# Edge stage: half of the tiles' bias added at eviction by VectorE, statistics of the source rows by ScalarE

### What is the reference?

```python
h = jnp.maximum(_layernorm(x, axis=-1), 0.0)             # x: 100000 x 256
q = (h @ Wq + bq).reshape(n, H, D)                       # H = 4, D = 64
k = (h @ Wk + bk).reshape(n, H, D)
v = (h @ Wv + bv).reshape(n, H, D)
score = jnp.einsum('ehd,ehd->eh', q[src], k[dst]) / np.sqrt(D)
m = jax.ops.segment_max(score, dst)
a = jnp.exp(score - m[dst])
sa = a / jax.ops.segment_sum(a, dst)[dst]
rst = jax.ops.segment_sum(v[src] * sa[..., None], dst).reshape(n, HD)
skip = h @ Wskip + bskip
gate = jax.nn.sigmoid(jnp.concatenate([skip, rst, skip - rst], axis=-1) @ Wg + bg)
rst = gate * skip + (1.0 - gate) * rst
rst = _layernorm(rst) * ln_scale + ln_bias
return x + jnp.where(rst > 0, rst, prelu_alpha * rst)
```

### Which lines change?

In the edge stage, tiles 2 and 3 of each step get no bias matmuls; their projections start the accumulation. VectorE adds the bias while it moves these two tiles from PSUM to SBUF (`edge_bias_add`), each after ScalarE's copy of that half's scores; ScalarE's copies of tiles 2 and 3 go. VectorE's `bn_stats` and `bn_aggr` of the four source tiles go from step 2 on, and ScalarE computes these means and variances two steps ahead with two accumulating passes per tile (`source_mean` stores the negative mean over the square root of 256; `source_variance` the mean squared difference). The bias of the normalisation is then made in two operations, one for the source columns. GpSimd lays out the bias in spare SBUF before its edge steps. `e_vs_copied` now counts two copies a step, and `e_vs_added` two additions.

```diff
         rows_idx = sb("rows_idx", [P, GF, 3 * R], i32)
         meta_b = sb("meta_b", [P, 2, META])
+        vs_bias = gate_rows[:, :, :].rearrange("p a f -> p (a f)")[:, 0:2 * HV].rearrange("p (a v) -> p a v", a=2)
+        stat_scr = [setup_scr[:, :], g13_bc[:, :], g23_bc[:, :], wd_sb[:, 0, 0:F]]
         idx_b = sb("idx_b", [P, EU, 3 * R], i32)
...
                         gather_dst(i + 3, j + 3, r)
+            rows = vs_bias[:, 0, :].rearrange("p (h v) -> p h v", h=H)
+            pool.wait_ge(setup_done, 2)
+            nc.gpsimd.memset(vs_bias[:, :, :], 0.0).then_inc(bias_step, 1)
+            pool.wait_ge(bias_step, 1)
+            nc.gpsimd.memset(rows[:, :, V - 1], 1.0).then_inc(bias_step, 1)
+            nc.gpsimd.tensor_copy(rows[:, :, 0:D], bv_bc[:, :].rearrange("p (h d) -> p h d", h=H)).then_inc(bias_step, 1)
+            nc.gpsimd.tensor_copy(rows[:, :, D], ubias[:, :]).then_inc(bias_step, 1)
+            nc.gpsimd.tensor_copy(vs_bias[:, 1, 0:F], bskip_bc[:, :]).then_inc(bias_step, 1)
+            nc.gpsimd.tensor_tensor(vs_bias[:, 1, F:F + 1], wmean[:, C:C + 1], bgate_bc[:, :], ALU.add).then_inc(bias_step, 1)
             e_steady(pool, e_step, 0, GF + 4)
...
                 dve.wait_ge(e_stats_ready, g + 1)
                 nc.vector.memset(wait_mark[:, 0:1], 0.0)
-                for r in range(R, R + 1) if e_fix(g, 0) else range(2 * R):
+                for r in range(R, R + 1) if e_fix(g, 0) else range(0 if isinstance(g, int) and g < 2 else R, 2 * R):
                     last = nc.vector.bn_aggr(emom[:, b, r, :], estats[:, b, r, :])
...
                 lo, hi = root_columns(i)
                 dve.wait_ge(e_rstd_ready, i + 3)
+                if lo == 0 and e_past(i, 0):
+                    dve.wait_ge(e_var_ready, R * (i + 1 if not e_fix(i, 2) else G - 2))
+                    nc.vector.scalar_tensor_tensor(out=ebias[:, b, 0:R], in0=emom[:, b, 0:R, 0], scalar=-F ** 0.5, in1=erstd[:, b, 0:R],
+                                                   op0=ALU.mult, op1=ALU.mult)
+                    lo = R
                 nc.vector.scalar_tensor_tensor(out=ebias[:, b, lo:hi], in0=emom[:, b, lo:hi, 0], scalar=-1.0, in1=erstd[:, b, lo:hi],
...
                 nc.vector.tensor_tensor(expo[:, :], seq[:, j % 2, :], seg_max[:, j % 2, :], ALU.subtract).then_inc(e_expo_ready, 1)
+            def edge_bias_add(g, j, r):
+
+                if not e_past(g, -1) and r == 2:
+                    dve.wait_ge(bias_step, 6)
+                if isinstance(g, int) and g == 2 and r == 2:
+                    dve.wait_ge(dense_written, 1)
+                dve.wait_ge(e_vs_ps_ready, R * g + r + 1)
+                dve.wait_ge(e_score_copied, 2 * g + r - 1)
+                nc.vector.tensor_tensor(vs[:, j % 4, r, :, :], vs_ps[:, r % 2, :, 0:HV], vs_bias[:, :, :], ALU.add).then_inc(e_vs_added, 1)
+
             def edge_values(g, j):
                 weight = aw[:, j % 2, :].rearrange("p (h t) -> p h t", t=R + 1)[:, :, 1:R + 1].rearrange("p h r -> p r h")
                 dve.wait_ge(e_aw_ready, g + 1)
-                dve.wait_ge(e_vs_copied, R * g + R)
+                dve.wait_ge(e_vs_copied, 2 * g + 2)
+                dve.wait_ge(e_vs_added, 2 * g + 2)
                 nc.vector.tensor_tensor(wv[:, :, :].rearrange("p r (h v) -> p r h v", h=H),
...
                     if mixed:
                         edge_coefficients(i - 2, j - 2, n)
-                    if loaded_next and not e_fix(i, 2):
-                        edge_stat(i + 2, j + 2, n)
                 if mixed:
...
                 if normed:
                     edge_positive(i - 3, j - 3)
+                if edges:
+                    edge_bias_add(i, j, 2)
                 if gated:
...
                 if rooted:
                     edge_bias(i, j)
+                if edges:
+                    edge_bias_add(i, j, 3)
...
+            def source_mean(g, j, r):
+
+                if r == 0:
+                    act.wait_ge(src_loaded[j % XR], 16 * R * (e_turns(g, j, XR, 0) + 1))
+                    act.wait_ge(e_xbias_ready, g - 1)
+                nc.scalar.activation(stat_scr[r], xsrc[:, j % XR, r * F:(r + 1) * F], ACT.Identity, scale=F ** -1.5,
+                                     accum_out=emom[:, j % 2, r, 0:1]).then_inc(e_mean_ready, 1)
+
+            def source_variance(g, j, r):
+
+                act.wait_ge(e_mean_ready, R * (g - 2) + r + 1)
+                nc.scalar.activation(stat_scr[r], xsrc[:, j % XR, r * F:(r + 1) * F], ACT.Square, scale=-F ** -0.5,
+                                     bias=emom[:, j % 2, r, 0:1], accum_out=emom[:, j % 2, r, 1:2]).then_inc(e_var_ready, 1)
+
             def edge_seed(i, j):
...
                 if e_live(i, 2):
                     act.wait_ge(e_mv_ready, i + 3)
+                if e_live(i, 2) and e_past(i, 0) and not e_fix(i, 2):
+                    act.wait_ge(e_var_ready, R * (i + 1))
                 if e_live(i, -2):
...
                     act.wait_ge(e_mix, 4 * (g - 4) + 3)
                 act.wait_ge(e_vs_ps_ready, R * g + r + 1)
-                if r >= 2 and not e_fix(g, 0):
-                    act.wait_ge(e_score_ready, 2 * g + r - 1)
                 nc.scalar.copy(vs[:, j % 4, r, :, :], vs_ps[:, r % 2, :, 0:HV]).then_inc(e_vs_copied, 1)
             def edge_scores(g, j, m):
+                act.wait_ge(e_score_ready, 2 * g + m + 1)
                 if e_past(g, -2):
...
                 if e_live(i, 1) and not e_fix(i, 1) and e_past(i, -1):
                     edge_norm(i + 1, j + 1, 0)
+                sourced = e_live(i, 2) and not e_fix(i, 2)
+                if sourced:
+                    for r in range(R):
+                        source_mean(i + 2, j + 2, r)
                 if edges:
                     edge_keys(i, j, 0)
                 if scored:
                     edge_weights(i - 1, j - 1)
+                if sourced:
+                    for r in range(2):
+                        source_variance(i + 2, j + 2, r)
                 if e_live(i, 0):
...
                 if e_live(i, 1):
                     edge_norm(i + 1, j + 1, 1)
+                if sourced:
+                    for r in range(2, R):
+                        source_variance(i + 2, j + 2, r)
                 if edges:
...
                     edge_negative(i - 3, j - 3)
                 if edges:
-                    edge_copy(i, j, 2)
                     edge_scores(i, j, 0)
                 if e_live(i, -1):
                     act.wait_ge(e_logit_ready, i)
                     nc.scalar.activation(eexp[:, (j - 1) % 2, :], logit[:, :], ACT.Exp, scale=-1.0).then_inc(e_eexp_ready, 1)
                 if edges:
-                    edge_copy(i, j, 3)
                     edge_scores(i, j, 1)
...
             pe.wait_ge(edge_loaded, 16 * NEDGE)
-            def edge_biases(g, j, m):
-
-                if not e_past(g, -1) and m == 0:
+            def edge_biases(g, j):
+
+                if e_past(g, -1):
+                    pe.wait_ge(e_vs_added, 2 * g)
+                    pe.wait_ge(e_score_copied, 2 * g)
+                else:
                     pe.wait_ge(yscaled, 2 * BLOCKS)
-                if e_past(g, -1) or m == 1:
-                    pe.wait_ge(e_vs_copied, R * g + 2 * m)
-                if e_past(g, -1) and m == 0:
-                    pe.wait_ge(e_score_copied, 2 * g)
-                for r in range(2 * m, min(2 * m + 2, e_rows(g))):
+                for r in range(min(2, e_rows(g))):
                     for side, at in ((0, WB['v']), (1, WB['s'])):
-                        nc.tensor.matmul(vs_ps[:, r % 2, side, 0:HV], ones3[:, :], bias3[:, at:at + HV], start=True, stop=False)
+                        nc.tensor.matmul(vs_ps[:, r, side, 0:HV], ones3[:, :], bias3[:, at:at + HV], start=True, stop=False)
...
                     if e_past(g, -1) or m >= 1:
                         pe.wait_ge((e_prod_ready, e_kT_ready)[side], n)
-                    if side == 1:
-                        edge_biases(g, j, m)
+                    if side == 1 and m == 0:
+                        edge_biases(g, j)
                     for c in range(C):
...
             def edge_project(g, j, r):
+                if r >= 2:
+                    pe.wait_ge(e_vs_copied, 2 * g + r - 1)
                 for c in range(C):
                     nc.tensor.matmul(vs_ps[:, r % 2, 0, 0:HV], hTe[:, j % 2, c, r * P:(r + 1) * P],
-                                     wv_sb[:, c, :, :].rearrange("p h v -> p (h v)"), start=False, stop=(c == C - 1))
+                                     wv_sb[:, c, :, :].rearrange("p h v -> p (h v)"), start=(r >= 2 and c == 0), stop=(c == C - 1))
                 for c in range(C):
                     last = nc.tensor.matmul(vs_ps[:, r % 2, 1, 0:F + 1], hTe[:, j % 2, C + c, r * P:(r + 1) * P], wskip_sb[:, c, :],
-                                            start=False, stop=(c == C - 1))
+                                            start=(r >= 2 and c == 0), stop=(c == C - 1))
```

(8 more changed lines are left out.)

### What did one profiled run look like?

One profiled execution on the slowest core, in us unless ns is written; L12 is line 12 of the kernel. 1 busy time (PEld: TensorE's weight loads), 2 busy tenths in 40 slices (PEclk: granted clock), 3 DMA queues, 4 the chain that ended last, 5 costly groups with the idle time before them and its releaser, 6 DMA issues. The chain is left out here.

```text
span 2150.3 us, 41260 instructions
## 1 busy us (share of the span) xinstructions
PE 2018.5 (94%) x9820; PEld 1435.8 (67%) x9820; DVE 2041.9 (95%) x6429; ACT 1777.1 (83%) x4625; POOL 1458.1 (68%) x1793
## 2 busy tenths in 40 slices
PE   5899999999999999999998999999999999999991
PEld 4677777777777777777775666676676666666660
DVE  7899999999999999999997699999999999999986
ACT  4899999999999999999996576777776776767762
POOL 4766666656565656666787578777888787888834
PEclk9999999999999999999998999999999999999995
DMA  4699999999999999999998323333333333333311
GB/s 148 162 281 280 271 279 277 276 270 277 280 272 282 280 274 279 274 273 281 291 309 225 108 86 113 111 110 107 106 106 110 110 110 108 103 111 110 111 67 49
DMA packets 124090, 412.77 MB, mean 192 GB/s; under 512 B 22080, under 2 KB 23444, under 8 KB 123984
## 3 DMA queue, kind: packets, MB, share of 16 engines
q0 software_dynamic: 56976, 177.29, 38.6%
q1 hardware_dynamic: 67008, 234.41, 28.4%
HBM read 259.41 MB, written 155.48 MB: 193 GB/s over the span
## 5 line engine op out<-in xcount | busy, mean ns | idle before, releaser
L1429 PE MATMUL y_ps<-wd_sb,hTe 128*128 128x257 f32 x3136 | 792.2, 395 | 0.0
L1429 PEld LDWEIGHTS y_ps<-wd_sb,hTe 128*128 128x128 f32 x3136 | 567.5, 191 | 150.5 <-issue 84.4
L1210 ACT ACTIVATE xn<-xt,xbias,rsqrt 128x256 f32<-128x256 f32 x784 | 406.6, 589 | 24.6 <-DVE xbias L663 19.7
L433 POOL TENSOR_TENSOR rsqrt<-rsqrt,nhalf 128x8 f32<-128x8 f32 (+1 forms) x200 | 329.7, 1648 | 15.7
L1248 ACT ACTIVATE prodT<-y_ps 128x256 f32<-128x256 f32 x784 | 288.3, 372 | 5.7 <-PE y_ps L1429 5.7
L431 POOL TENSOR_TENSOR rsqrt<-moments,guard 128x8 f32<-128x8 f32 (+1 forms) x200 | 40.7, 204 | 369.9 <-DVE moments L654 359.1
L507 POOL DMA_INDIRECT xt<-in_x,idx_b x197 | 249.9, 1269 | 59.4 <-issue 57.7
L645 DVE BATCH_NORM_STATS2 xstats<-xt 128x6 f32<-128x256 f32 x784 | 273.9, 411 | 4.3 <-DMA xt<-in_x 4.3
L613 POOL DMA_INDIRECT out_rows<-ut,idx_b x197 | 228.3, 1159 | 53.2 <-issue 53.2
L743 DVE TENSOR_TENSOR wy<-y_ps,lns_bc 128x514 f32<-128x514 f32 x392 | 248.0, 673 | 8.4 <-ACT prodT L1248 8.4
L500 POOL DMA_INDIRECT xsrc<-in_x,idx_b x196 | 215.4, 1099 | 58.9 <-issue 53.6
(11 more groups left out here) (196 smaller groups left out, 4004.4 us busy)
## 6 DMA issues: line engine op xcount, KB each, us to landing
xt<-in_x SPq DMA_DIRECT2D x196, 512.0 KB, 6.7
ut<-in_x POOLq DMA_DIRECT2D x100, 512.0 KB, 7.0
out_rows<-ut SPq DMA_DIRECT2D x100, 512.0 KB, 5.8
vs<-in_x POOLq DMA_DIRECT2D x96, 512.0 KB, 7.0
out_rows<-vs SPq DMA_DIRECT2D x96, 512.0 KB, 5.7
states<-acc SPq DMA_DIRECT2D x49, 536.0 KB, 2.8
xt<-in_x,idx_b POOLq DMA_INDIRECT x197
out_rows<-ut,idx_b POOLq DMA_INDIRECT x197, 2.5
```

Source lines behind the costliest of these rows:

```text
L433: nc.gpsimd.tensor_tensor(rsqrt2[:, b, lo:hi], rsqrt2[:, b, lo:hi], nhalf[:, lo:hi], ALU.pow).then_inc(rsqrt_ready, 1)
L1210: last = nc.scalar.activation(xn[:, b, r * F:(r + 1) * F], xt[:, j % XS, r * F:(r + 1) * F], ACT.Identity, bias=xbias[:, b, r:r + 1], scal ...
L1429: last = nc.tensor.matmul(y_ps[:, r, 0:F + 1], hT[:, b, (C * r + c) * P:(C * r + c + 1) * P], wd_sb[:, c, :], start=False, stop=(c == C - 1))
```

### How long did it take before?

| What | Value |
| --- | --- |
| Time, median of 3 executions (lowest to highest) | 2149.67 us (2149.27 to 2151.76) |
| Profiled execution: time; span | 2152.04 us; 2150.3 us |
| PE (TensorE matmul) busy | 2018.5 us, 94% |
| DVE (VectorE) busy | 2041.9 us, 95% |
| ACT (ScalarE) busy | 1777.1 us, 83% |
| POOL (GpSimd) busy | 1458.1 us, 68% |

### What was expected?

TensorE bounds the edge stage before the change, VectorE at about 18.6 us a step after it; with 0.2 us allowed for late rows, a step falls from 19.05 to 18.8, over 49 steps 10 to 12 us: 2139 us, range 2119 to 2163.

### Did it help?

The kernel now needs 2.3% more time.

| | Median, us | Ratio to before (95% interval) |
| --- | --- | --- |
| before, same chip | 2150.28 | 1 |
| changed kernel | 2200.39 (2198.89 to 2202.48) | 1.023 (1.0217 to 1.0242) |

The forecast was 2139 us; the changed kernel is 50 us slower than before.

The account below looks back on a forecast made before the run.

Parts of the forecast that it names:

- the sum: Edge stage, per step: TensorE from 18.94 to about 18.3 us, VectorE from 18.25 to about 18.6, ScalarE's passes in idle time.
- The chain of coefficients: VectorE, edge step: four dependent small coefficient operations stay, about 0.8 us of the 1.65 us they take with the statistics.
- an addition: VectorE, edge step: each of two added bias additions of 528 columns from PSUM costs 0.67 us.
- ScalarE's passes: ScalarE, edge step: eight added passes of about 0.37 us each fit into its 237 idle us of 800.
- destination rows that come late: Edge step: six ScalarE passes stand ahead of the normalised destination rows TensorE asks for; 0.2 us a step allowed.
- The rival that the prediction named: ScalarE's accumulator reads do not overlap, passes cost nearly 0.6 us, TensorE waits some 0.4 us a step more: 2168 us; slower 0.27.

### Why was the prediction wrong?

**The step that failed: GpSimd was not in the sum.** The prediction named TensorE as the bound of the edge stage, VectorE as the next, gave ScalarE's work its price, and left out the fourth engine that works there; its row showed only 614 busy us of 800. But GpSimd's DMA instructions are each followed by about 0.3 us of issue, 141 us in that stretch of the kernel before (47.7, 47.3 and 45.9 us for the three kinds), and 7.5 us behind its index copy. That is 763 us of 800, as full as VectorE. From 1300 to 2050 us of the kernel before GpSimd waited for VectorE 2.7 us in all; the other 32.5 us of its waiting came after its last gather. It had no spare time in a step that the sum could take for granted.

**The main cause: GpSimd became the bound, because its instructions run into VectorE's.** In the changed kernel a step took 20.5 us instead of 19.05 from 1300 to 2100 us, and GpSimd waited for nobody. The gathers came late: ScalarE's means waited 39 us for them, and TensorE 50 us for the rows behind (21 us once GpSimd was relieved). With two of the four scatters of result rows of each step left out the changed kernel took 2141.09 us instead of 2200.39; the same omission moved the kernel before only from 2151 to 2148.57. With two of VectorE's operations of two SBUF inputs, the layer norm's multiplication and addition, replaced by operations of one input and nearly the same length, GpSimd's index copy fell from 1.02 to 0.21 us, the mark behind it from 1.03 to 0.19, and the kernel took 2156.95 us.

Undisturbed, the index copy, two marks (additions of one column), eight gathers and four scatters that GpSimd runs in a step are busy for 12.6 us together (0.21, 0.19, 1.01 and 0.98 us each). What it is busy beyond that is time in which it was held. In the steps begun between 1300 and 1920 us that was 2.7 us a step in the kernel before, 4.2 in the changed one, 3.0 with the two operations replaced, 2.3 with the statistics alone and 4.5 with the bias alone. The three kernels at 2150 to 2157 us and the two at 2200 us or more stand apart by it. The index copy and the mark behind it are 0.8 of the 1.5 us that the changed kernel added, and 0.2 of the 1.8 us that the bias alone added; the rest lies with gathers, scatters and the second mark.

**Which operations hold GpSimd.** A copy or a mark of GpSimd that begins while VectorE multiplies or adds two tiles in SBUF ends 0.05 us after VectorE does. An indirect DMA that begins there ends about 0.89 us after it: 187 of them, begun beside VectorE's addition of the residual rows at least 0.3 us before its end, ended 0.85 to 0.93 us after it in eight traces. VectorE's new additions have one input in PSUM and do not do this: 107 copies and marks begun inside one took 0.18 to 0.21 us, 68 indirect DMAs 1.00 to 1.03. In the kernel with half of the scatters (`gate_rows` is the SBUF space that holds the bias):

```profile
1710.81 0.70 DVE L915 TENSOR_TENSOR vs<-y_ps,gate_rows 128x528 f32<-128x528 f32 x1
...
1710.83 0.19 POOL L617 TENSOR_TENSOR pool_mark<-ones 128x1 f32<-128x1 f32 x1 [1.17 <-DVE ut L1092]
```

The Trainium skill's page "SBUF — State Buffer", section "Who interferes with whom", states this: a VectorE instruction with two SBUF inputs contends with a GpSimd instruction that reads SBUF, one with at most one SBUF input (outside the two-port modes) does not. The trace agrees on both (1.02 against 0.21 us, and 0.19). The same section of the Trainium skill reports a probe in which `tensor_tensor` did not stall DMA. The indirect DMAs here, which take their indices from SBUF, are held by it: in the changed kernel a gather begun at 1783.82 beside the `tensor_tensor` that ran from 1783.36 to 1784.59 took 1.66 us and ended 0.89 us after it. The measurement decides.

**Which half of the change did it.** The bias half. Statistics on ScalarE alone gave 2155.12 us, bias on VectorE alone 2225.80, and 2161.84 when two of the four scatters were left out as well. The additions do not hold GpSimd themselves, so what is left to them is to move the other operations of VectorE against GpSimd's order; that is argued, not shown by a run. Why the order settles in longer collisions with the bias half and in shorter ones without it stays open.

**What was right, or wrong only in size.** With GpSimd relieved by half of its scatters, TensorE was busy for 18.3 us a step and VectorE for 18.6, as forecast (18.3 and 18.6), and the regular step took 18.79 us, where 18.8 was forecast. The chain of coefficients alone takes 0.88 us (1700.76 to 1701.64 in the changed kernel) where 0.8 was estimated; an addition takes 0.70 us where 0.67 was taken. ScalarE's passes follow each other every 0.40 us (means) and 0.49 us (variances) where 0.37 was taken. For destination rows that come late 0.2 us a step was allowed; with the statistics alone moved, TensorE waited only 2.1 us in 800 for normalised rows. Against the kernel before with the same scatters left out the change wins 7.5 us (2141.09 against 2148.57), where 10 to 12 were forecast: the forecast set its 18.8 us against a mean of 19.05, which holds some longer steps, while the regular step before took 18.94.

**The rival that the prediction named was wrong too.** It gave a slower kernel a chance of 0.27, because the accumulator reads behind ScalarE's eight passes would not overlap, each pass would cost nearly 0.6 us, and the kernel would take 2168 us. The kernel is slower, but by another path. The reads (0.19 us each) overlap with the next pass, as they did in the dense stage of the kernel before, where such passes begin 0.37 us apart; the statistics moved alone cost 4 us (2155.12 against 2150.95).

### What carries over to other kernels?

Add an engine's issue gaps to its busy time before calling it free: from 1300 to 2050 us GpSimd was 80% busy in the kernel before, and 99% occupied. Being full did not yet make it the bound there, as two scatters less a step gave only 2 us; it meant that a longer hold had nowhere to go. Where VectorE and GpSimd work side by side, a change of VectorE's order can also be a change of GpSimd's time, even if no GpSimd instruction of the step is touched; look for GpSimd instructions that end just as VectorE's end, gathers and scatters included. An engine that waits for nobody while the others wait for its transfers is the first to suspect as the bound, and leaving out a little of its work, in both kernels, tests it.

### What was not expected of the hardware?

The size of the hold: a copy of 12 indices takes five times as long (1.02 instead of 0.21 us) when it begins beside a VectorE operation of 1.22 us on two SBUF tiles. And TensorE's granted clock, 1.00 (2.4 GHz) in the edge stage before, averaged 0.96 to 0.97 from 1500 us on in the changed kernel, where TensorE waited for rows in most steps; with half of the scatters left out it was 0.98 to 1.00. The clock does not explain the loss: with the bias alone moved it was 0.99 to 1.00 from 1300 to 2100 us, TensorE was idle for longer (714 of 800 us busy against 748), and the kernel was slower still.
